# Attention in a two-layer kernel: scores in two pairs of PSUM banks with one maximum over both halves, and one ring of three banks for everything else

## The diff under test

- S: the two units of a pair go to the two banks of one of two double tiles, and wait for and report to one semaphore count: 6 units to a step where there were 12. VectorE takes one maximum over both banks, 6 instructions to a step where there were 12. S uses four banks where it used three, a pair waits for the maximum of two pairs before.
- `psM` is gone. Turned x, Q, K, V and the turned maxima take their places in the ring of three banks of the exponentials: `RING` lists the 56 uses in one sequence in their order on TensorE, and each waits for what last used its bank.
- The copy of the turned maxima out of PSUM goes from VectorE to ScalarE, behind the second exponential of a step.
- GpSimd issues the 12 placing DMAs of Q and K in four lots of 3 between the clearings, where it issued two lots of 6.

```diff
-        psS = [ctx.enter_context(nc.psum_tensor(f"psS{i}", [P, T], F32)) for i in range(3)]
+        psS = [ctx.enter_context(nc.psum_tensor(f"psS{i}", [P, 2, T], F32)) for i in range(2)]
         psE = [ctx.enter_context(nc.psum_tensor(f"psE{i}", [P, T], F32)) for i in range(3)]
         psY = ctx.enter_context(nc.psum_tensor("psY", [P, T], F32))
-        psM = ctx.enter_context(nc.psum_tensor("psM", [P, T], F32))
...
-        UN = 12
+        UN = 6
         EN = 12
...
-        s_units = [(j, p, h, 2 if j < 2 else 1) for j in range(TT) for h in ((0,) if j < 2 else (0, 1)) for p in range(2)]
+        s_units = [(j, h, 2 if j < 2 else 1) for j in range(TT) for h in ((0,) if j < 2 else (0, 1))]
...
+        RING = []
+        for st in range(G):
+            if st == 0:
+                RING.append((st, "X"))
+            for what in ORDER:
+                before = {(0, "S3"): "Q", (0, "S5"): "K", (2, "S4"): "W"}
+                if (st, what) in before:
+                    RING.append((st, before[st, what]))
+                if what == "M":
+                    RING.append((st, "M"))
+                if what[0] == "E":
+                    RING += [(st, 2 * int(what[1]) + p) for p in range(2)]
+        def ring_bank(st, kind):
+            return psE[RING.index((st, kind)) % 3]
+        def wait_ring(eng, b, st, kind):
+            at = RING.index((st, kind))
+            older = [(b, k) for k in range(at - 3, -1, -3)]
+            if not isinstance(b, int) or b > 0:
+                older += [(b - 1, k) for k in range(len(RING) - 1, -1, -1) if k % 3 == at % 3]
+            for bb, k in older:
+                st_, kind_ = RING[k]
+                if in_ring(bb, st_, kind_):
+                    if isinstance(kind_, int):
+                        eng.wait_ge(s_ex, EN * (G * bb + st_ - 2) + kind_ + 2)
+                    elif kind_ in "QK":
+                        eng.wait_ge(s_rst, 2 * bb + 3 + (kind_ == "K"))
+                    else:
+                        eng.wait_ge(s_mf, freed(bb, st_, kind_))
+                    return
...
@@ gpsimd @@
-                        place_q(pool, 1 - b % 2, s_op)
+                        place_q(pool, 1 - b % 2, s_op, 0)
...
                     if st == 2 and more:
-                        pool.wait_ge(s_pw, 32 * b + 32)
-                        place_k(pool, 1 - b % 2, s_op)
+                        place_q(pool, 1 - b % 2, s_op, 1)
                     for j in range(1, TT):
                         clear_future(u, j)
+                        if st == 2 and more and j < 3:
+                            if j == 1:
+                                pool.wait_ge(s_pw, 32 * b + 32)
+                            place_k(pool, 1 - b % 2, s_op, j - 1)
@@ tensor @@
-                            both = []
-                            for u in (2 * k, 2 * k + 1):
-                                j, p, h0, nh = s_units[u]
-                                w = P * (j + 1)
-                                out = psS[u % 3][:, 0:nh * w].rearrange("p (h k) -> p h k", h=nh)
-                                both.append((j, p, h0, w, out))
-                                if not isinstance(b, int) or UN * G * b + UN * g + u > 2:
-                                    pe.wait_ge(s_su, UN * G * b + UN * g + u - 1)
+                            j, h0, nh = s_units[k]
+                            w = P * (j + 1)
+                            u = UN * g + k
+                            both = [psS[k % 2][:, p, 0:nh * w].rearrange("p (h k) -> p h k", h=nh) for p in range(2)]
+                            if not isinstance(b, int) or UN * G * b + u > 1:
+                                pe.wait_ge(s_su, UN * G * b + u)
+                            for out in both:
                                 pe.matmul(out[:, :, P * j:w], identb[:], maskq[:, 0:nh, :], start=True, stop=False, skip_group_check=True)
...
-                                    if h == 0 and (not isinstance(b, int) or EN * u_exp + u > 2):
-                                        pe.wait_ge(s_ex, EN * u_exp + u - 1)
+                                    if h == 0:
+                                        wait_ring(pe, b, st, u)
...
                             pe.wait_ge(s_hl, 2 * (G * b + st))
-                            pe.wait_ge(s_mf, use_max(b, st, last))
+                            wait_ring(pe, b, st, "M")
@@ vector @@
-                    if k == 2:
-                        if there(G * b + st - 1):
-                            dve.wait_ge(s_mr, use_max(b, st, last) + 1)
-                            if there(G * b + st - 2):
-                                dve.wait_ge(s_mrow, 32 * (G * b + st - 1))
-                            dve.tensor_copy(mT[:], psMb[0:2 * HG, 0:T]).then_inc(s_mf, 1)
...
-                        dve.tensor_reduce(mx[:, j, 2 * p + h0:2 * p + h0 + nh], psS[k % 3][:, 0:nh * w].rearrange("p (h k) -> p h k", h=nh),
-                                          AX, ALU.max).then_inc(s_su, 1)
-                    if k == 7 and st == 0 and not last:
-                        split(b + 1, 0)
+                        if nh == 1:
+                            out, src = mx[:, j].rearrange("p (c h) -> p c h", c=2)[:, :, h0], psS[k % 2][:, :, 0:w]
+                        else:
+                            out = mx[:, j].rearrange("p (c h) -> p c h", c=2)
+                            src = psS[k % 2][:, :, 0:2 * w].rearrange("p c (h k) -> p c h k", h=2)
+                        dve.tensor_reduce(out, src, AX, ALU.max).then_inc(s_su, 1)
+                    if k == 3 and st == 0 and not last:
+                        split(b + 1, 0, ring_bank(0, "Q"))
@@ scalar @@
+            def copy_max(b, st, last):
+                act.wait_ge(s_mr, use_max(b, st, last) + 1)
+                if there(G * b + st - 2):
+                    act.wait_ge(s_mrow, 32 * (G * b + st - 1))
+                act.activation(mT[:], ring_bank(st, "M")[:].bitcast(BF16)[0:2 * HG, 0:T], ACT.Copy).then_inc(s_mf, 1)
...
+                    if k == 1 and there(G * b + st - 1):
+                        copy_max(b, st, last)
```

More of the change, by code:

```diff
@@ L111, in attention @@
         s_vinit = sem("vinit")
-        s_rows = [sem(f"rows{i}") for i in range(2)]
+        s_rows = sem("rows")
         s_stat = sem("stat")
@@ L117, in attention @@
         s_mf = sem("misc_free")
+        s_rst = sem("rest_ready")
         s_hi = sem("hi_ready")
@@ new lines, in attention, with in_ring, freed @@
+        assert len(RING) == EN * G + MISC
+        def in_ring(b, st, kind):
+            if kind == "M":
+                return there(G * b + st - 1)
+            if isinstance(kind, int):
+                return there(G * b + st - 2)
+            return not isinstance(b, int) or b < nb - 1
+        FREE0 = 2
+        FREE = G + 2
+        def freed(b, st, kind):
+            if isinstance(b, int) and b >= nb - 1:
+                return FREE0 - 1 + FREE * (nb - 1) + G * (b - nb + 1) + st + 1
+            if isinstance(b, int) and b == 0 and kind == "X":
+                return FREE0 + 1
+            return FREE0 - 1 + FREE * b + (["X", "M0", "M1", "M2", "W", "M3"].index(kind + str(st) if kind == "M" else kind)) + 1
@@ new lines, in ring_bank @@
+        def ring_bank(st, kind):
[15 more added lines that the diff above has]
+                    return
+            eng.wait_ge(s_mf, FREE0)
+            eng.wait_ge(s_rst, 2)
@@ L162, in attention, with place_q @@
         ROWS = ((0, 3), (24, 2), (40, 1))
-        def place_q(eng, n, landed):
+        def place_q(eng, n, landed, p):
             for row, k in ROWS:
[L166 to L171, removed]
-            for row, k in ROWS:
[L173 to L177, removed]
+                q_src = qkv_scr[n, 0, 0:k].rearrange("a (d c h) q -> c (a d) (h q)", d=D, c=2)[p]
+                lo = HALF * p + row
+                eng.dma_start(qop[n][lo:lo + 8 * k].rearrange("p h q -> p (h q)"), q_src).then_inc(landed, 16)
@@ L179, in half, with place_k @@
+        def place_k(eng, n, landed, p):
+            for row, k in ROWS:
+                k_src = qkv_scr[n, 1, 3 - k].rearrange("(d c h) q -> c d (h q)", d=D, c=2)[p]
+                lo = HALF * p + row
+                eng.dma_start(kop[n][lo:lo + 8 * k].rearrange("p h q -> p (h q)"),
+                              k_src.unsqueeze(0).to_broadcast([k, D, HH * T])).then_inc(landed, 16)
         def half(tile, p, hi):
@@ L209, in _ @@
                                               (qop[n], ROW_ALIBI, ROW_MAX, c_rows[p, ROW_END - ROW_ALIBI:])):
-                        sp.dma_start(tile[HALF * p + lo:HALF * p + hi].rearrange("p h q -> p (h q)"), src).then_inc(s_rows[n], 16)
+                        sp.dma_start(tile[HALF * p + lo:HALF * p + hi].rearrange("p h q -> p (h q)"), src).then_inc(s_rows, 16)
             for k in range(2):
@@ L217, in _ @@
                 sp.dma_start(qkv_scr[0, k].rearrange("a p q -> p a q"), parts[k][:]).then_inc(s_head, 16)
-            place_q(sp, 0, s_first)
```

(107 more changed lines are left out.)

1 line of the change is left out of this document (removed).

## The program it belongs to

```python
qkv = jnp.einsum('btc,fc->btf', x, W_attn)              # x: (16, 512, 128), already normalised
q, k, v = jnp.split(qkv, 3, axis=-1)                    # -> b h t d, with h = 16, d = 8
scores = jnp.einsum('bhqd,bhkd->bhqk', q, k) * scale
bias = slopes[:, None, None] * rel[None, :, :]
bias = jnp.where(causal[None, :, :], bias, -jnp.inf)
att = jax.nn.softmax(scores + bias[None], axis=-1)
y = jnp.einsum('bhqk,bhkd->bhqd', att, v)
y = y.transpose(0, 2, 1, 3).reshape(b, t, c)
x = x + jnp.einsum('btc,oc->bto', y, W_proj)
```

## Where the time went without the edit

| what | value |
|---|---|
| median of 3 runs | 1757.72 us |
| the profiled execution: its time | 1757.59 us |
| the profiled execution: its span | 1755.6 us |
| the part from 44 to 700 us: all attention, of which from 300 to 650 us: PE / DVE / ACT / POOL busy | 294.81 / 268.77 / 212.70 / 191.77 of 350 us |
| granted clock of TensorE from 300 to 650 us | 0.94 |
| maxima from the scores (line 492), whole run | 768 instructions, 426.0 us busy |
| exponentials (line 558), whole run | 768 instructions, 362.8 us busy |

### Its profile

One profiled execution on the slowest core, in us unless ns is written; L12 is line 12 of the kernel. 1 busy time (PEld: TensorE's weight loads), 2 busy tenths in 40 slices (PEclk: granted clock), 3 DMA queues, 4 the chain that ended last, 5 costly groups with the idle time before them and its releaser, 6 DMA issues. The chain is left out here.

```text
span 1755.6 us, 34339 instructions
## 1 busy us (share of the span) xinstructions
PE 1285.4 (73%) x8762; PEld 706.8 (40%) x8763; DVE 1215.9 (69%) x3720; ACT 825.1 (47%) x2009; POOL 1016.6 (58%) x1053
## 2 busy tenths in 40 slices
PE   2888888888888889768017266627279999999997
PEld 1233333333333333267006223317246565656565
DVE  2777777777777777567752288867766666666664
ACT  0466666666566666501303266643334444444444
POOL 1455555555455554343015379867158888888887
PEclk7899999999899999955558665555589999999999
DMA  4433332332232333154014301300423333333333
GB/s 117 131 80 80 80 79 78 87 79 78 70 78 81 85 79 100 62 186 168 5 45 92 73 24 30 122 7 24 174 31 42 42 42 42 42 42 42 42 42 40
DMA packets 79600, 124.66 MB, mean 71 GB/s; under 512 B 22418, under 2 KB 47442, under 8 KB 75458
## 3 DMA queue, kind: packets, MB, share of 16 engines
q0 software_dynamic: 44480, 57.01, 18.0%
q1 hardware_dynamic: 27026, 53.99, 9.5%
q10 hardware_dynamic: 8032, 12.93, 2.0%
HBM read 65.65 MB, written 57.68 MB: 70 GB/s over the span
## 5 line engine op out<-in xcount | busy, mean ns | idle before, releaser
L492 DVE TENSOR_REDUCE mx<-psS 128x1 f32<-128x384 f32 (+3 forms) x768 | 426.0, 597 | 165.1 <-PE psS L383 156.0
L558 ACT ACTIVATE probs<-psE 128x512 f32<-128x512 f32 (+2 forms) x768 | 362.8, 528 | 233.9 <-PE psE L398 224.2
L293 POOL TENSOR_SCALAR_AFFINE_SELECT probs<-probs 128x512 f32<-128x512 f32 x256 | 162.4, 642 | 231.7 <-ACT probs L558 231.5
L1970 POOL DMA_INDIRECT out<-ex_y,ex_idx x144 | 236.7, 1644 | 47.1 <-issue 43.0
L410 PE MATMUL psY<-probs,vaug 128*32 128x512 f32 (+3 forms) x2048 | 209.4, 473 | 42.3 <-POOL probs L293 42.2
L379 PE MATMUL psS<-maskq,identb 128*128 128x128 bf16 (+1 forms) x768 | 160.7, 252 | 54.5 <-DVE mx L492 50.0
L1961 POOL DMA_INDIRECT ex_xg<-expert_tab,ex_idx x144 | 142.1, 987 | 66.0 <-issue 42.0
L379 PEld LDWEIGHTS psS<-maskq,identb 128*128 128x128 bf16 x768 | 63.8, 98 | 244.4 <-DVE mx L492 186.1
L1944 DVE SCALAR_TENSOR_TENSOR ex_h<-ex_psG,ex_w,ex_up 128x352 f32<-128x352 f32 x144 | 84.0, 584 | 109.1 <-ACT ex_w L2045 106.9
L398 PE MATMUL psE<-qop,kop 63*128 63x512 bf16 (+3 forms) x1024 | 140.7, 308 | 2.7 <-ACT probs L558 2.7
L383 PE MATMUL psS<-kop,qop 61*128 61x128 bf16 (+3 forms) x1024 | 141.7, 316 | 0.0
(11 more groups left out here) (323 smaller groups left out, 2549.0 us busy)
## 6 DMA issues: line engine op xcount, KB each, us to landing
y_scr<-ysb SPq DMA_DIRECT2D x64, 256.0 KB, 2.0
qkv_scr<-parts POOLq DMA_DIRECT2D x30, 384.0 KB, 3.0
qop<-qkv_scr POOLq DMA_DIRECT2D x30, 192.0 KB, 4.5
kop<-qkv_scr POOLq DMA_DIRECT2D x30, 192.0 KB, 5.0
expert_tab<-table_rows SPq DMA_DIRECT2D x1, 4352.0 KB, 13.5
pj_num<-y_scr SPq DMA_DIRECT2D x16, 256.0 KB
pj_rec<-rec_scr SPq DMA_DIRECT2D x16, 256.0 KB
x_scr<-x_all ACTq DMA_DIRECT2D x16, 256.0 KB, 3.6
```

Of the source, the lines that this page charges most:

```text
L293: pool.affine_select(diag, diag, [[0, HG], [1, P]], ALU.is_ge, 0.0, base=0, channel_multiplier=-1).then_inc(s_msk, 1)
L492: dve.tensor_reduce(mx[:, j, 2 * p + h0:2 * p + h0 + nh], psS[k % 3][:, 0:nh * w].rearrange("p (h k) -> p h k", h=nh), AX, ALU.max).then_i ...
L558: act.activation(probs[st % 2][j][:, 2 * p + h0:2 * p + h0 + nh, :].rearrange("p h q -> p (h q)"), psE[k % 3][:, 0:nh * W[j]], ACT.Exp).th ...
L1970: pool.indirect_dma_start(out, bass.IndirectOffsetOnAxis(ap=idx[t % 8][:], axis=0), y[m][:], None, compute_op=ALU.add).then_inc(s_sc[m], 16)
```

## Timing with the edit

Run time went down by 1.7%.

The changed kernel takes 1727.85 us, the median of 4 runs (1721.95 to 1732.18), beside 1758.49 us before. The ratio is 0.9832 with a 95% interval of 0.9814 to 0.985: 1.7% faster. The prediction was 1727 us.

A forecast was written before the change was run, and what follows sets the result against it. TensorE was taken to set attention's pace; gains of 3 x 0.55 + 0.3, or 1.95 us a sequence, made 31 us over sixteen, so 1757.7 - 31 gave about 1727 us, range 1703 to 1746 us.

The forecast's parts named there:

- TensorE sets the pace: Attention: TensorE's matmuls idled 47.4 us for scores banks VectorE had not reduced and 42.2 us for GpSimd's clearing.
- 0.77 us of each step is a wait for VectorE: Scores in attention, 62 steps of 10.5 us: with two pairs of banks this wait should nearly vanish.
- The wait for the turned maxima grows by 0.2 us in three steps of four: Steps other than a sequence's first: 0.23 us wait already; TensorE arrives earlier, so 0.2 off 0.77 leaves 0.55 us.
- The first step gains 0.3 us: First step of a sequence: GpSimd's clearing chain, 5.4 us from rest of Q to V1, stays; gain 0.3 us.
- Each of the three other steps gains 0.55 us: Other three steps of a sequence: 0.77 us of wait less 0.2 us for the turned maxima, 0.55 us each.
- the sum: Whole attention: 3 x 0.55 + 0.3, or 1.95 us a sequence; sixteen gain 31 us, 1757.7 - 31 about 1727 us.
- ScalarE has room for the copy: Copy of the turned maxima, 0.4 us a step, goes to ScalarE, which is 61% busy and can take it.
- the shared ring costs little: Ring of banks: strongest way to a slower result, held unlikely; exponentials and copies fill ScalarE some 7 us of a step.
- The danger named: Shared ring: TensorE held at maxima or Q and K banks about 1 us more per step than saved, near 1800 us; unlikely.
- VectorE's saved 1.3 us a step: VectorE in each step: six fewer reductions save 0.9 us, the copy that goes to ScalarE 0.4 us.

## Review

### Why the prediction was right

The main cause of the 30 us is that TensorE may now write a pair of scores while VectorE has not touched the pair before, and it acts almost wholly in one step of four: with only that freedom taken away (the second unit of a pair waiting for the first maximum of the pair just before, twelve maxima in both kernels) the kernel took 1759.35 us where it had taken 1738.37 us, 21 us more, and TensorE's waits for VectorE's maxima went from 18.0 to 48.8 us. From the first to the last turned maxima the two traces differ by 18.6 us, and the fourth steps alone by 16.9 us, where VectorE also makes the statistics of a later one. The other third is the merged maximum: 1738.37 us with twelve maxima to a step beside 1727.85 us with six, 10.5 us by these medians, and 14 us by the two ratios to the kernel before (0.9914 and 0.9832 of 1757.7), since the two were not timed together. A sequence in the traces lengthens by 0.64 us with twelve, or 10 us in sixteen.

Point by point, as the prediction put it:

- **TensorE sets the pace, and 0.77 us of each step is a wait for VectorE; it should nearly vanish.** Mostly right: 48.2 us fell to 14.7 us. Nearly all of what stays is in the fourth step (0.84 us of each), where VectorE first makes the statistics of a later sequence for 1.7 us. The mean of 0.77 us, taken for every step, hid that: before, the four steps waited 0, 0.70, 0.67 and 1.53 us.
- **The wait for the turned maxima grows by 0.2 us in three steps of four.** Right in kind, and in size as a mean: at the end of the first, second and third step of a sequence it grew by 0.05, 0.23 and 0.43 us, in all from 5.4 to 14.3 us. TensorE now meets the two last reductions, of 1221 ns each, and the two small instructions behind them.
- **The first step gains 0.3 us, since what TensorE gains behind Q becomes waiting for GpSimd.** The mechanism was right and even stricter than put. From the start of the rest of Q to V1 it is 5.39 us beside 5.40, and from the turned maxima of that step to V1 it is 10.68 beside 10.72 us, and 10.68 to 10.73 in the four other kernels, whatever was changed at the scores. The step gained 0.12 us by the mean, and nothing at a like clock (12.27 to 12.33 us before, 12.22 to 12.42 us after, at 0.99 to 1.00). The rows of the changed kernel:

```profile
328.06 0.68 DVE L515 TENSOR_TENSOR rest<-psE,parts 128x512 f32<-128x512 f32 x1
...
333.45 1.21 PE L469 MATMUL psY<-probs,vaug 128*32 128x384 f32 x8 [2.58 <-POOL probs L348]
```

- **Each of the three other steps gains 0.55 us.** This is the step that failed: they gained 0.24, 0.20 and 1.42 us. Their sum, 1.86 us, is near the 1.65 us put, so a sequence gained 1.98 us where 1.95 us were forecast, but by luck of a mean. Even the 0.20 us are not a gain of each third step: in most sequences it went from 9.79 to 9.87 us, and the mean fell by the tenth sequence alone (14.30 to 10.65 us), through the smaller lots of GpSimd's DMAs, which the sum did not have. In the second and third steps the whole wait of 0.7 us went, yet 0.42 and 0.63 us came back at once as waits for the turned maxima (0.23 and 0.43) and for ScalarE's exponentials (0.19 and 0.20): the prediction had taken off 0.2 for the first and nothing for the second. TensorE's busy time hardly moved there (8.68 to 8.74 us in the second; 8.8 to 8.9 us in the third, the tenth sequence apart). In the fourth the wait fell by 0.69 us and the busy time by 0.71 us (8.68 to 7.97), and the sum had no term for the second. In one such step the twelve mask matmuls were busy 2.79 us before and 1.92 us after, every other matmul of the attention the same: the two of a pair, which had waited apart, now run together. Two of them in the kernel before, each shown as 0.23 us, and a pair in the changed kernel, 0.28 us:

```profile
336.10 0.23 PE L379 MATMUL psS<-maskq,identb 128*128 128x128 bf16 x1
336.73 0.23 PE L379 MATMUL psS<-maskq,identb 128*128 128x128 bf16 x1 [0.40 <-DVE mx L492]
...
319.94 0.28 PE L439 MATMUL psS<-maskq,identb 128*128 128x128 bf16 x2 [0.28 <-DVE mx L549]
```

So a wait between the units of a pair costs more than the wait row shows.

- **ScalarE has room for the copy, and the shared ring costs little.** Right: ScalarE took on 36.2 us of copies. TensorE's new waits for the exponentials are 7.6 us. With the ring, the copy on ScalarE and the four lots but the old scores the kernel took 1759.35 us, 0.0 to 0.4% over the kernel before. The danger named (TensorE held for about 1 us more in every step than it saves, 1800 us) did not come; by the prediction's own numbers that sum would be 1757.7 + 64, or about 1822 us.
- **VectorE's saved 1.3 us a step.** The prediction priced them but gave them no part of the sum. The runs do: the merged maximum gave 10 to 14 us of a possible 58 (64 x 0.9), the copy moved away some 3.5 us of 26. VectorE's work had a price here only where it was late, in the fourth step and in front of the turned maxima.

Two things outside the sum nearly met: the first turned maxima came 2.1 us earlier, and the drain of the attention took 4.5 us longer, with a fall of the clock that came in some kernels and not in others (below). That 1727.85 us lie so near the forecast of 1727 us is thus in good part luck: the mechanism, fewer waits for the scores' banks, was right and is the main cause, but one step of four gave 1.42 us where 0.55 were put, the three others 0.2 us or less at a like clock, and the merged maximum and the smaller lots of DMAs acted without a term in the sum.

The Trainium skill, page "Perfetto Trace Analysis", section "Matmul Optimizations", asks to make use of all 8 PSUM banks. Both kernels here hold all 8. What gave 21 us was which of them TensorE may fill at one time: a bank taken from a tile that was used eight times in a sequence and given to the scores pays only with a wait rule that lets TensorE go ahead.

### What to carry to other kernels

When two engines pass tiles through PSUM, ask first which wait ties the producer to the consumer's latest piece, and give the banks to that pair; here the freed wait gave 21 us, and 58 us of work taken off the consumer 10 to 14 us. Split a mean wait by step before pricing its removal: here one step of four carried 1.42 of 1.98 us, and the step with a fixed chain through another engine carried almost nothing. Look behind a mean at the single steps, and at their clock, too: the third step's mean fell by 0.20 us, though it became longer in 13 of 14 sequences. After such a change look for the next joint in order: here it is GpSimd's clearing of V1, 37 us in all, which none of the changes at the scores touched.

### What the runs showed of the hardware

The granted clock of TensorE fell in some traces while it was nearly as busy as in others where it stayed up. In the drain of the attention the kernel before kept 1.00 (2.4 GHz) to 736 us:

```profile
core 0: us, PE busy (x) PEld busy (x) DVE busy (x) ACT busy (x) POOL busy (x), PEclk, DMA share, GB/s
...
726.00:731.00 5.00, 3.90 (x35) 1.24 (x35) 2.17 (x1) 4.51 (x11) 1.86 (x3) 1.00 0.00 0
731.00:736.50 5.50, 3.66 (x41) 0.95 (x40) 0.00 (x0) 3.21 (x8) 1.86 (x3) 1.00 0.41 134
```

The changed kernel, in the same stretch of its work (same columns), fell to about 0.5 (1.2 GHz) from 692 us on:

```profile
686.70:692.00 5.30, 4.08 (x38) 1.23 (x38) 5.30 (x1) 4.39 (x11) 1.27 (x2) 1.00 0.14 51
692.00:697.00 5.00, 4.17 (x24) 0.93 (x24) 1.12 (x1) 2.80 (x6) 1.27 (x2) 0.52 0.01 2
697.00:702.00 5.00, 4.62 (x27) 0.99 (x25) 0.00 (x0) 3.11 (x7) 1.27 (x2) 0.50 0.44 144
```

Between 686.7 us and the fall TensorE had stood still for 1.03 us at the longest (from 688.9 us, for an exponential). That stretch took 20.1 us where it had taken 15.6 us. The kernel with twelve maxima kept 1.00 there and took 16.6 us; the one with the two lots and the one with the old depth fell to 0.5 and took 21.4 and 21.3 us; the one with the copy on VectorE fell for a part of it and took 18.6 us. So a fall comes with the old depth as with the new, and what sets it off was not tried. The Trainium skill, page "TensorE: Matmul & The Clock Gate", section "What's actually happening", has the clock follow how busy TensorE has been; here it was busy for 4.17 of 5 us at 0.52 and for 3.90 of 5 us at 1.00, though the slower clock itself lengthens the matmuls, so these rows do not show what came first.

Inside the attention the clock also fell, for a short time, at the joint of the first and second step, around the end of the wait of about 2.6 us for GpSimd's clearing: in the changed kernel in 13 of 14 sequences, and behind the same wait in the one other not. By where it came it lengthened the first step (13.4 us for 12.3), or the second (9.9 us for 8.8), or a part of each, and 1.1 us is nearly as much as the change gives in the fourth. A single step of one trace is therefore no measure of a change of a few tenths of a microsecond.
